# Self-attention of a decoder layer: one head at a time, or pairs of heads on the two row halves of TensorE

**Profile.** The page is one execution under the profiler, slowest core; times in us unless marked ns, Lnnn a source line. Parts: engine busy times, 40 slices in busy tenths (PEclk is TensorE's granted clock), DMA queues, the critical chain, the costliest instruction groups (busy, mean ns, idle before and its releaser), DMA issues. The chain is left out here.

```text
span 1063.0 us, 17460 instructions
## 1 busy us (share of the span) xinstructions
PE 905.8 (85%) x5618; PEld 549.9 (52%) x5618; DVE 663.2 (62%) x1154; ACT 456.3 (43%) x687; POOL 484.3 (46%) x284
## 2 busy tenths in 40 slices
PE   4888888888748999999999999999999969269950
PEld 3556555664535555555555555555555525147740
DVE  1647475665646787877787878778777636412215
ACT  1544333533313556455565565555555503123310
POOL 4000000000002686776777877877768712715441
PEclk9989898998976999999999999999999979569985
DMA  7790220300341101101011011011110110114314
GB/s 208 176 205 1 69 84 13 115 24 26 115 149 50 50 26 49 43 31 49 25 49 49 25 49 49 25 49 30 44 49 25 35 39 18 52 39 125 112 34 119
DMA packets 78744, 67.11 MB, mean 63 GB/s; under 512 B 5174, under 2 KB 65710, under 8 KB 78588
## 3 DMA queue, kind: packets, MB, share of 16 engines
q1 hardware_dynamic: 73148, 60.12, 20.0%
q0 software_dynamic: 2880, 5.59, 1.6%
q10 hardware_dynamic: 2688, 1.05, 0.4%
HBM read 35.59 MB, written 27.90 MB: 60 GB/s over the span
## 5 line engine op out<-in xcount | busy, mean ns | idle before, releaser
L969 POOL TENSOR_TENSOR psum<-psum,probsx 128x1024 f32<-128x1024 f32 (+1 forms) x128 | 313.5, 2449 | 11.1
L1165 DVE TENSOR_REDUCE halves<-mx 128x2 f32<-128x668 f32 x256 | 212.5, 851 | 79.0 <-PE mx L1012 76.2
L1119 ACT ACTIVATE probsx<-sc 128x1024 f32<-128x1024 f32 x192 | 196.5, 1025 | 54.5 <-PE sc L1044 44.6
L1053 PE MATMUL sc<-probsx,v 128*64 128x512 f32 x768 | 178.7, 600 | 2.0 <-ACT probsx L1119 1.2
L969 POOL TENSOR_TENSOR psum<-probsx 128x1024 f32<-128x1024 f32 x32 | 76.7, 2398 | 134.4 <-ACT probsx L1119 134.4
L1173 DVE RECIPROCAL rdenx<-denx 128x512 f32<-128x512 f32 x32 | 107.3, 3353 | 30.0 <-ACT denx L1129 30.0
L1053 PEld LDWEIGHTS sc<-probsx,v 128*64 128x64 f32 x768 | 50.3, 136 | 108.9 <-issue 83.6
L452 POOL DMA_DIRECT2D cs<-in_ctx x4 | 2.2, 554 | 226.5 <-DVE cn L339 218.2
L1012 PE MATMUL mx<-k_hi,q_hi 64*128 64x334 f32 x512 | 85.5, 348 | 2.2 <-ACT k_hi L1108 0.8
L1038 PE MATMUL sc<-q_hi,k_hi 64*128 64x512 f32 x384 | 86.3, 445 | 0.4 <-ACT probsx L1119 0.4
L1042 PE MATMUL sc<-q_hi,k_lo 64*128 64x512 f32 x384 | 76.1, 391 | 0.0
(11 more groups left out here) (223 smaller groups left out, 1563.3 us busy)
## 6 DMA issues: line engine op xcount, KB each, us to landing
v<-vals SPq DMA_DIRECT2D x32, 384.0 KB, 3.1
vals<-vout SPq DMA_DIRECT2D x20, 512.0 KB, 3.3
w<-wpair SPq DMA_DIRECT2D x32, 256.0 KB, 3.1
xslots<-empty SPq DMA_DIRECT2D x16, 325.0 KB
xe<-xslots SPq DMA_DIRECT2D x8, 325.0 KB, 3.2
yrows<-zero SPq DMA_DIRECT2D x4, 512.0 KB
wf<-in_L_ffn_c_fc SPq DMA_DIRECT2D x8, 256.0 KB, 3.5
wp<-in_L_ffn_c_proj SPq DMA_DIRECT2D x8, 256.0 KB, 3.8
```

Of the source, the lines that this page charges most:

```text
L969: summed.done(pool.tensor_tensor(psum[s][0:n, :, :], probs[0:n, :, 0, :] if c == 1 else psum[s][0:n, :, :], probs[0:n, :, c, :], ALU.add))
L1053: last = pe.matmul(o_ps[h * DH:(h + 1) * DH, :], v[s][:, c, h * DH:(h + 1) * DH], probs[:, h, c, :], start=(c == 0), stop=(c == KC - 1))
L1119: expd.done(act.activation(probs[0:rows, :, c, :], sc[c % 2][0:rows, :, :], ACT.Exp, scale=CROSS_SCALE))
L1165: maxed.done(dve.tensor_reduce(halves[:, k, t, :], mx[k][:, :, 0:HALF], AX_X, ALU.max, negate=True))
```

**Old kernel.**

- median of 3 runs: 1062.89 us (1061.29 to 1064.64)
- profiled execution: 1064.48 us, span 1063.0 us
- TensorE matmul (PE) busy: 905.8 us, 85% of the span
- weight loads (PEld): 549.9 us, 52%
- VectorE (DVE): 663.2 us, 62%
- ScalarE (ACT): 456.3 us, 43%
- GpSimd (POOL): 484.3 us, 46%
- mean granted TensorE clock: 0.931 of full speed

**Computes.**

```python
q = (x @ wq).reshape(Bq, Tq, 2, 4, 128)          # 8 heads in 2 groups of 4
k_lat = (x @ wk_down).reshape(Bq, Tq, 2, 32)     # latents of width 32
v_lat = (x @ wv_down).reshape(Bq, Tq, 2, 32)
k = jnp.einsum('bkhl,ld->bkhd', k_lat, wk_up)
v = jnp.einsum('bkhl,ld->bkhd', v_lat, wv_up)
scores = jnp.einsum('bqhrd,bkhd->bhrqk', q, k) * scale
scores = jnp.where(causal, scores, jnp.finfo(scores.dtype).min)
probs = jax.nn.softmax(scores, axis=-1)
y = jnp.einsum('bhrqk,bkhd->bqhrd', probs, v).reshape(Bq, Tq, 1024) @ wo
x = _layernorm(x + y)
```

**Change tried.**

- Two heads of a pair are computed together. The query of a pair fills 128 rows: 64 for each head, the 32 query rows twice. One tile holds the high parts, a second one the low parts, with the row of negated maxima in place of the second copy; the keys have two tiles to match (high and low; high and ones). A head's matmul takes 64 rows, and the two heads stand on the two row halves.
- The second pass has no mask matmul. GpSimd writes zeros above the diagonal into the exponentials of each diagonal tile.
- PSUM is two double banks for maxima and two for scores; queries, keys, transposes, value latents use the first two, sums, outputs and the tail of the batch before the last two.
- All batches are unrolled, in steps of one pair. The maxima of the next pair are taken in the step of this one, and the tail of the batch before is spread over the four steps.
- Sums and outputs are first copied out of PSUM by ScalarE. ScalarE alone stores the values for the cross stage.
- The weights of the first two pairs of the cross stage are loaded by GpSimd at the end of the self stage, and the output projection of batch 0 moves from the start of the close stage to the end of the cross stage. Wout is loaded before the cross loop.
- Memsets of the weights' padding in the setup go.

In the diff, where a function of the new self stage stands whole, the lines that it replaces are left out.

```diff
+        def twice(x, c):
+            return x[:].rearrange("p r (i c l) -> p (r i) c l", i=2, c=2)[:, :, c, :]
...
-            pool.memset(C["aq_hi"][:].bitcast(F32), 0.0).then_inc(consts, 1)
-            pool.memset(C["aq_lo"][:].bitcast(F32), 0.0).then_inc(consts, 1)
-            pool.memset(C["wk_hi"][:].bitcast(F32), 0.0).then_inc(consts, 1)
-            pool.memset(C["wk_lo"][:].bitcast(F32), 0.0).then_inc(consts, 1)
...
+            for h in range(2):
+                first = 2 * DL * h + DL
+                pool.memset(f(k_one[first:first + DL, :, :]), 0.0).then_inc(zeroed, 1)
+                pool.wait_ge(zeroed, 5 + 2 * h)
+                pool.memset(f(k_one[first:first + 1, :, :]), 1.0).then_inc(zeroed, 1)
+                pool.wait_ge(zeroed, 6 + 2 * h)
...
+        q_two = [m.sb(f"q_two{s}", [P, T], F32R) for s in range(2)]
+        q_row = [m.sb(f"q_row{s}", [P, T], F32R) for s in range(2)]
+        k_two = m.sb("k_two", [P, KVS, T], F32R)
...
-        ring = [m.pb(f"ring{k}", [P, T]) for k in range(RING)]
-        tail_ring = [m.pb(f"tail_ring{k}", [P, T]) for k in range(TAIL_RING)]
-        o_ps = m.pb("o_ps", [P, T])
-        den_ps = m.pb("den_ps", [P, T])
+        mx = [m.pb(f"mxs{k}", [P, 2, T]) for k in range(2)]
+        sc = [m.pb(f"scs{k}", [P, 2, T]) for k in range(2)]
+        q_ps, k_ps, t_ps, x_ps, v_ps = mx[0][:, 0, :], mx[0][:, 1, :], mx[1][:, 0, :], mx[1][:, 1, :], mx[1][:, 1, 0:NT * KVS * DL]
+        den_ps, o_ps, tail_ps = sc[0][:, 0, :], sc[0][:, 1, :], [sc[1][:, 0, :], sc[1][:, 1, :]]
...
+            def select(p):
+                r = p % PB
+                for j in range(NT):
+                    exp_done.now(pool, p, j + 1)
+                    tiles = probs[:, 2 * r:2 * r + 2, SELF_AT[j]:SELF_AT[j] + P]
+                    selected.done(pool.affine_select(out=tiles, in_=tiles, compare_op=ALU.is_ge, fill=0.0, base=0,
+                                                     pattern=[[0, 2], [1, P]], channel_multiplier=-1))
...
+            pool.wait_ge(stored, 16 * SETUP_STORES)
+            for s in range(2):
+                load_pair_weights(pool, C, s, s, C["w_first"])
...
+            def keys(g):
+                if g:
+                    maxed.now(pe, 2 * g - 1, 3)
+                x_low.now(pe, g // KVS, 1)
+                k_done.done(three(k_ps, C["wk_hi"][:, g % KVS, :], C["wk_lo"][:, g % KVS, :], xT_hi[:], xT_lo[:]))
+            def query(p):
+                if p:
+                    maxed.now(pe, p - 1, 3)
+                x_low.now(pe, p // PB, 1)
+                q_done.done(three(q_ps, C["aq_hi"][:, p % PB, :], C["aq_lo"][:, p % PB, :], xT_hi[:], xT_lo[:]))
+            def values_low(b):
+                maxed.now(pe, b * PB + 1, NT)
+                x_kept.now(pe, b, 1)
+                for t in range(NT):
+                    last = pe.matmul(v_ps[:, t * KVS * DL:(t + 1) * KVS * DL], xT[:, t * P:(t + 1) * P], C["wvd"][:],
+                                     start=True, stop=True)
+                v_done.done(last)
+            def max_scores(p, units):
+                g = p % PB // 2
+                for i in units:
+                    t = NT - 1 - i
+                    if i == 0:
+                        q_low.now(pe, p, 1)
+                        k_low.now(pe, p // 2, 2)
+                    elif i == 1:
+                        if p:
+                            row_in.now(pe, p - 1, 2)
+                        if p == 0:
+                            x_kept.now(pe, 0, 1)
+                        elif p >= 2 and (p - 2) % PB == 0:
+                            v_kept_low.now(pe, (p - 2) // PB, 1)
+                        elif p >= 2 and (p - 2) % PB == 1 and (p - 2) // PB + 1 < B:
+                            x_kept.now(pe, (p - 2) // PB + 1, 1)
+                    else:
+                        maxed.now(pe, p, i - 1)
+                    n = max(256, P * (t + 1))
+                    for h in range(2):
+                        pe.matmul(mx[i % 2][:, h, 0:n], q_two[p % 2][half[h], t * P:(t + 1) * P], k_two[half[h], g, 0:n],
+                                  start=True, stop=False)
+                for i in units:
+                    t = NT - 1 - i
+                    for h in range(2):
+                        last = pe.matmul(mx[i % 2][:, h, t * P:(t + 1) * P], C["ident_b"][:], C["mask"][:], start=False, stop=True)
+                    m_done.done(last)
+            def max_row(p):
+                maxed.now(pe, p, NT)
+                for t in range(NT):
+                    last = pe.transpose(t_ps[:, t * P:(t + 1) * P], nmax[:, t, :], C["ident"][:])
+                t_done.done(last)
+            def scores(p, j):
+                g = p % PB // 2
+                if j == 0:
+                    row_in.now(pe, p, 2)
+                    k_high.now(pe, p // 2, 3)
+                    if p:
+                        exp_done.now(pe, p - 1, 3)
+                    if p >= 2 and p % 2 == 0:
+                        den_out.now(pe, p // 2 - 1, 1)
+                        o_out.now(pe, p // 2 - 1, 1)
+                elif j == 1:
+                    if p:
+                        exp_done.now(pe, p - 1, NT)
+                    b, r = divmod(p - 1, PB)
+                    if p and b:
+                        if r == 0:
+                            y_done.now(pe, b - 1, 1)
+                        elif r == 1:
+                            kv_full.now(pe, b - 1, 2)
+                        else:
+                            v_out.now(pe, b - 1, KC if r == 2 else 2 * KC)
+                else:
+                    exp_done.now(pe, p, j - 1)
+                n = SELF_N[j]
+                for h in range(2):
+                    pe.matmul(sc[j % 2][:, h, 0:n], k_two[half[h], g, j * P:(j + 1) * P], q_two[p % 2][half[h], j * P:T],
                               start=True, stop=False)
-                    unit.done(pe.matmul(o[:, 0:P], C["ident_b"][:], C["maskT"][:], start=False, stop=True))
+                for h in range(2):
+                    last = pe.matmul(sc[j % 2][:, h, 0:n], k_one[half[h], g, j * P:(j + 1) * P], q_row[p % 2][half[h], j * P:T],
+                                     start=False, stop=True)
+                s_done.done(last)
 
             def weigh(g, o, weight):
                 for j in range(NT):
                     for r in range(REP):
-                        p = probs[:, REP * g + r, SELF_AT[j]:SELF_AT[j] + SELF_N[j]]
-                        last = pe.matmul(o[DL * r:DL * r + DL, j * P:T], weight(j), p, start=(j == 0), stop=(j == NT - 1))
+                        tile = probs[:, REP * (g % KVS) + r, SELF_AT[j]:SELF_AT[j] + SELF_N[j]]
+                        last = pe.matmul(o[DL * r:DL * r + DL, j * P:T], weight(j), tile, start=(j == 0), stop=(j == NT - 1))
                 return last
 
-            def denominators(i, g):
-                probs_done.now(pe, i, NT * REP * (g + 1))
-                oT_done.now(pe, i, g) if g else oT_done.before(pe, i, KVS)
-                sum_done.done(weigh(g, den_ps, lambda j: C["ones"][:, 0:DL]))
-            def values(i, g):
-                vlat_done.now(pe, i, 1)
-                o_done.done(weigh(g, o_ps, lambda j: vlat[:, j, g * DL:(g + 1) * DL]))
-            def output_rows(j):
-                oT_done.now(pe, j, KVS)
-                o = begin_tail(j, "y")
+            def denominators(g):
+                exp_done.now(pe, 2 * g + 1, NT)
+                selected.now(pe, 2 * g + 1, NT)
+                den_done.done(weigh(g, den_ps, lambda j: C["ones"][:, 0:DL]))
+            def values(g):
+                v_kept_low.now(pe, g // KVS, 1)
+                at = g % KVS * DL
+                o_done.done(weigh(g, o_ps, lambda j: vlat[:, j, at:at + DL]))
+            def output_rows(b):
+                exp_done.now(pe, min((b + 1) * PB, N - 1), NT)
+                if b == B - 1:
+                    v_out.now(pe, b - 1, 2 * KC)
+                oT_done.now(pe, KVS * b + 1, 1)
                 for t in range(NT):
                     for g in range(KVS):
-                        last = pe.matmul(o[:, t * P:(t + 1) * P], oT[:, g, t * P:(t + 1) * P], C["bo"][:, g, :],
+                        last = pe.matmul(tail_ps[0][:, t * P:(t + 1) * P], oT[:, g, t * P:(t + 1) * P], C["bo"][:, g, :],
                                          start=(g == 0), stop=(g == KVS - 1))
-                tail_unit.done(last)
-            def turn_inputs(j):
-                lat_done.now(pe, j, NT)
-                o = begin_tail(j, "lT")
...
+            def project_values(b, chunks):
+                for c in chunks:
+                    if c == 0:
+                        kv_high.now(pe, b, 2)
+                        kv_low.now(pe, b, 2)
+                        pe.wait_ge(split_low, 3)
+                    if c in (0, KC // 2):
+                        exp_done.now(pe, min((b + 1) * PB + 2 + c // (KC // 2), N - 1), NT)
+                    for k in range(2):
+                        if c:
```

(311 more changed lines are left out.)

481 lines of the change are left out of this document (133 added, 348 removed).

**Estimate beforehand.** Where the change acts, TensorE in order with waits in between was taken as the bound. Self stage 65, cross weights 7 and output projection 6 us off 1063 gave 985 us, range 955 to 1010.

**After the run.** Change in run time: -3.2%.

| | before | after |
|---|---|---|
| median | 1062.58 us (1061.29 to 1064.64) | 1028.29 us (1027.54 to 1028.82) |
| ratio, 95% interval | | 0.9675 [0.9658, 0.9692] |
| span of the profiled execution | 1063.0 us | 1026.6 us |
| TensorE busy | 905.8 us | 870.4 us |
| VectorE busy | 663.2 us | 637.1 us |

What follows compares the result with a forecast made beforehand.

Steps and rivals of the forecast that it cites:

- TensorE's own saving: Self stage: pairing two heads removes some 2.2 us of TensorE work a pair, 9 us a batch of four pairs.
- half as many round trips are half the waiting: Self stage: four heads' score round trips, with maxima of 1.68 us a head, become two-head ones, half as many.
- the first batch, forecast at 16 us less: Self stage, first batch, which carries no tail: some 16 us saved.
- the walk through the steps: Self stage: new order walked by durations gives steps of 9, 13, 12 and 15 us, 49 a batch against 65 to 69.
- 7 us from the cross stage's first weights: Start of the cross stage: the wait of 6.7 us for the first cross weights goes.
- the end of the cross stage: First output projection moves from the close stage into the cross stage's end, worth about 6 us by estimate.
- The other side: Shared banks and in-order queues serialise: steps over 17 us instead of 12, time near 1070 us; chance of slower 0.03.

**Why the prediction was wrong.**

The change makes the kernel 34 us faster (ratio 0.9675 [0.9658, 0.9692]); 78 us were forecast, and the time lies above the range. **The main cause of the gain** is the TensorE work that pairing takes out of the batches which also carry the tail of the batch before: there 65.6 to 68.5 us a batch became 53.1 to 57.5, as TensorE's busy time fell by 9.9 to 13.5 us a batch. With each query computed twice, as much as before the change, the kernel took 1038.05 us, 8.7 us more; with the second mask back on TensorE and GpSimd's zero fill left out, 9.1 us more (4.6 in the trace). **The main cause of the missing 44 us** is that the forecast also halved the waits, and they were not halved: a step of one pair is a chain through VectorE's maxima, which pairing shortens little. TensorE idled 8.9 to 9.0 us in each batch with a tail before, and 7.2 to 10.5 us after; in the first batch its idle time grew from 7.9 to 16.8 us. With the maxima taken over half of the columns, and nothing else changed, the kernel took 1010.42 us, 18.5 us less. By the traces some 25 of the missing us lie in the first batch, 14 in the other three and 8 in the passage to the cross stage, while the cross stage with its end gave 4 more than forecast.

- *Right: TensorE's own saving.* Two head matmuls of 64 rows do run side by side in the self stage: in the trace after, one such couple of score matmuls of 384 columns starts at 136.78 and the next couple at 136.95 us, 0.17 us for two. The forecast of 2.2 us a pair, about 9 us a batch, is borne out by TensorE's busy time: in the second, third and fourth batch it fell by 11.9, 9.9 and 13.5 us (56.7, 59.5 and 59.5 to 44.8, 49.6 and 45.9), at a clock that was even lower.

- *Wrong: that half as many round trips are half the waiting.* The forecast counted four heads' trips as two, with a reduction of 1.68 us a head. But a pair's reductions take both heads' columns: 1.22 + 0.95 + 0.69 + 0.42 = 3.3 us, against twice 1.9 us before (each the sum of the four means by shape). The reductions of a trip are 1.7 times as long, and there are half as many trips. The first batch has no tail to fill TensorE. There, before, heads followed each other in 5.5 and 5.8 us, so 11.3 us a pair (exponentials at 35.02, 40.50 and 46.29 us, clock 0.85). After, the first two pairs followed each other in 11.6 us (39.73 and 51.30), at a clock of 0.65, and in a kernel whose self stage is the very same program in 10.1 us (39.66 and 49.74), at 0.88. So at a like clock 1.2 us was gained a pair, less than the 2.2 us that were forecast for TensorE's work alone, and nothing is left that the halved waits would have given. The Trainium skill, "VectorE: DVE Perf Modes", section on the perf-mode tier table, lists `tensor_reduce` with one speed only, for any operand. The trace agrees: 1225 ns for 1024 elements and 693 ns for 512, 1.04 ns an element, and before the change 679 ns for 512 and 414 ns for 256, again 1.04.

- *Wrong: the first batch, forecast at 16 us less, took 9.1 us more* (63.9 against 54.8 us). The first exponentials come 4.9 us later after the first copy of the turned x (18.0 against 13.2 us), since, by the program's order, a whole pair's maxima and the next pair's first two units stand ahead of the first scores. Then VectorE's other work stands ahead of the reductions in its queue: before the maxima of the fourth step it did a reciprocal (3.35 us at 75.43), a product and the split of the value weights (1.22 us at 79.43), and the reductions began at 80.68 although their matmuls had ended about 77.2 us. With the forecast gain that did not come, this is 25 of the missing us. With the maxima taken over half of the columns the first batch took 54.2 us, 9.7 less. The clock does not explain this: it was 0.82 there, and in a kernel with the change's own self stage that had 0.81 the first batch took 63.2 us. How the rest is shared between these causes is not shown.

- *Wrong: the walk through the steps.* It gave 9, 13, 12 and 15 us; from one query copy to the next it is 14.8, 13.2, 13.5 and 15.4 us in batch 1, 56.9 us in place of 49. The step that was mis-sized most, as far as these distances tell, is the first of a batch, by 5.8 us. There VectorE takes the sum of rows and the moments before the copy of the value latents, and TensorE's next maxima wait for that copy: 8.9 us in three batches,

```profile
PE mxs L532 <- DVE vlat L847: 8.9, 3, 3.0
```

  With that copy moved ahead the kernel took 1023.59 us, 5.5 us less than the change. It got back less than the wait, as the moments then stood ahead of the reductions instead (2.59 us of waiting in one batch). The forecast's sum has a slip besides: 17 us in three batches and 16 in the first make 67 us, not the 65 that it took off.

- *Not foreseen: the clock.* TensorE did less between the same waits, and its granted clock in the self stage was 0.67 to 0.93 where it had been 0.93 to 0.94: 87 us at half clock, not 30. Useless matmuls put into its waits brought the half-clock time down to 54 us, and the kernel took 1028.95 us, the same as without (its first batch took 61.5 instead of 63.9 us, the others together 2.4 us more). An estimate from one pair of stretches with equal work: from the first maxima matmul to the query's copy it was 7.9 us at mostly half clock (48.90 to 56.78) and 6.0 us at the full one (135.27 to 141.28). 1.9 us in each of the four steps or so that fit into the 57 us (87 less 30) makes some 8 us. And in a kernel whose self stage is the very same program, the first 23 us ran at 1.00 where they had 0.67 here, the whole first batch at 0.81 where it had 0.67, and it still took 63.2 us (21.10 to 84.25). That the clock is not the main cause is shown; the 8 us are only estimated.

- *Wrong: 7 us from the cross stage's first weights.* Loaded ahead, they left the list of waits, and the wait of 6.67 us for them became one of 5.21 us for nothing that the profile names. The engines enter the cross stage together: after the last value projection at 287 us, GpSimd's and VectorE's first work of that stage begins only at 291.35 and 291.92 us.

```profile
286.90 0.40 PE L477 MATMUL scs<-wv_hi,kvT_lo 128*128 128x512 f32 x1
291.27 0.39 SPq L1030 DMA_DIRECT2D wout<-in_L_xattn_Wout  x1
291.35 0.53 POOL L1036 MEMSET nmaxx<- 128x512 f32 x1 [38.29 <-POOLq L310]
...
292.51 0.76 PE L1063 MATMUL mx<-kvall_hi,w 128*128 128x512 f32 x1 [5.21 <-issue]
```

  Before the change it was much the same: the last value projection ended about 312.8 us, GpSimd's first work of the cross stage began at 316.66 us, the load of the weights was issued only at 316.92 us, and the first cross matmul started at 319.50 us. So at most 2.6 of the 6.7 us were the load's, and the wait became 1.5 us shorter. The stretch from the last exponentials to the first cross matmul was still 40.4 us before and 41.0 after, as the tail that runs alone in it took some 2 us more (33.7 us before, 35.8 after, up to the end of the last projection). What holds all engines for some 4 us between the stages in both kernels is open: the last stores of the values, which begin no earlier than their copies at 286.86 us, are a candidate, and this was not tried.

- *Right: the end of the cross stage.* 6 us were estimated for moving the first output projection there. The stretch from the first cross matmul to the first sum of rows of the close stage is 10.1 us shorter. With the projection put back alone the kernel took 1034.06 us, 4.0 us more than the change, and in its trace that stretch is 8.4 us longer. TensorE projects the first half while it would wait for the last denominators:

```profile
824.10 3.70 PE L1180 MATMUL mx<-oall,wout 128*128 128x512 f32 x8
827.73 1.08 PE L1142 MATMUL mx<-psum,ones 128*64 128x512 f32 x4
```

- *The other side,* a step of over 17 us by shared banks and in-order queues, did not come: from one query copy to the next it was 15.6 us at most. But in-order queues did cost something: where the copy of the value latents stood behind the tail's work on VectorE, moving it ahead was worth 5.5 us.

**What to carry to other kernels.**

When two units of work are joined, count for each engine on the chain what a joined round trip costs: an engine that handles both in parallel (TensorE on its row halves) halves its part, an engine that takes them one after the other (VectorE's reduction) does not. Look in the trace for a stretch without the filling work, here the first batch: it shows the bare chain. Here that chain was shortened by 1.2 of 11.3 us a pair at a like clock, and the gain came where the filled engine was the limit. Before a saving of queue time is booked, check which work stands in the same queue ahead of the chain's next link: the place of one short copy in VectorE's queue was worth 5.5 us here.

**What the runs showed of the hardware.**

TensorE's clock went down as its work was cut: 0.93 to 0.94 in the self stage before, 0.67 to 0.93 after, and 0.79 to 1.00 where useless matmuls filled its waits. It also differed between executions of the same self stage: the first 23 us of the self stage stood at 0.67 in the profiled execution of the change, and at 1.00 in that of a kernel which differs only in the cross and close stages. GpSimd's fill above the diagonal took 424 ns for 256 columns, and TensorE waited for it 1.0 us in all (groups by shape, after):

```profile
L419 POOL TENSOR_SCALAR_AFFINE_SELECT probs<-probs 128x256 f32<-128x256 f32 x64 | 26.3, 424 | 194.7 <-ACT probs L725 194.6
...
L584 PE MATMUL scs<-probs,ones 128*32 128x512 f32 x64 | 10.4, 728 | 1.0 <-POOL probs L419 1.0
```
